# Raw x, W and lora_B loaded into the buffers of their low parts, a ring of 20 W chunks, and a re-ordered front

## The edit

Raw x now lands in the memory that the low part of x takes later (`x_raw` and `x_lo` share an address), and likewise raw W (`w_raw`, `w_lo`) and raw lora_B (`b_raw`, `b_lo`); VectorE subtracts in place. Exceptions are the six single chunks of W, which land in `res`, and the first pair of each later block, which lands in `w_first`, since its raw values are needed until the next pair is added. As the raw rings are gone, W's ring has 20 chunks (10 pairs). Loads of block 0 wait for nothing; a load of pair i waits until TensorE has used pair i-10 (the first pair of blocks 2 to 4: until the former content of `w_first` has been added). A pair is now the even and the odd rows of 256, so that a partition reads two neighbouring rows. `add_pair` stands ahead of `lo_w`. lora_B is one load. The places of the attention steps, products, spread, low-rank products, residual loads and the values of `AHEAD` are new, and at the boundary `lo_u` stands ahead of `sum_kernels`. The warm-up matmuls ahead of the first chunk are 4 of 128 columns and 8 of 438, in place of 6 of 438.

```diff
-RING = CHUNKS
-WRAW = 6
-WPAIRS = WRAW // 2
-XRAW = 4
+RING = 20
+RPAIRS = RING // 2
-PE_HIDDEN1, PE_HIDDEN2, PE_LOGITS, PE_TRANSPOSE, PE_SPREAD = 1, 3, 5, 9, 11
-ACT_GELU1, ACT_GELU2, ACT_EXP = 3, 5, 8
-DVE_MAX, DVE_NORM, DVE_DIAGONAL = 7, 8, 9
+PE_HIDDEN1, PE_HIDDEN2, PE_LOGITS, PE_TRANSPOSE, PE_SPREAD = 1, 2, 3, 6, 8
+ACT_GELU1, ACT_GELU2, ACT_EXP = 4, 5, 7
+DVE_MAX, DVE_NORM, DVE_DIAGONAL, DVE_COPIES = 6, 7, 8, 10
-AHEAD = [None, [1, 1, 1, 2, 2, 2, 3, 3], [3, 3, 3, 4, 4, 5, 5, 5], [5, 5, 6, 6, 6, 7, 7, 7]]
-WARM_UP = 6
-SPREAD0_AT, LOW_AT, HWT_AT, MIX0_AT = 1, 4, 9, [11, 12, 13, 14]
+EARLY = PAIRS + 4
+PRODUCTS_AFTER = {PAIRS: (0, 1), PAIRS + 1: (2, 3), PAIRS + 2: (4, 5), PAIRS + 3: (6, 7)}
+WSUM0_AFTER = PAIRS
+LORA_SPLIT = 4
+AHEAD = [None, [3, 3, 4, 4, 4, 5, 5, 6], [6, 6, 7, 7, 7, 7, 7, 7], [7, 7, 7, 7, 7, 7, 7, 7]]
+WARM_SMALL, WARM_UP = 4, 8
+SPREAD0_AT, LOW_AT, HWT_AT, MIX0_AT = 3, 5, 9, [11, 12, 13, 14]
...
+        def sb_pair(raw, low, shape):
+            at = -(-nc.sbuf_base // 32) * 32
+            ctx.enter_context(nc.sbuf_tensor(low + "_place", shape, F32))
+            return nc.alloc_sbuf_tensor_at(raw, shape, F32, offset=at), nc.alloc_sbuf_tensor_at(low, shape, F32R, offset=at)
...
+        def rows_of(src, u):
+            c0, c1 = chunks_of(u)
+            i = c0 % CHUNKS // 2 * 2
+            rows = src[i:i + 2, :, :].rearrange("c p n -> (c p) n").rearrange("(p j) n -> p j n", j=2)
+            return rows[:, c0 % 2:c0 % 2 + c1 - c0, :]
+        def w_land(u):
+            c0, c1 = chunks_of(u)
+            k, w, slot = c1 - c0, WIDTH[c0 // CHUNKS], c0 % RING
+            if u < SINGLES:
+                return res[:, c0:c1, 0:w]
+            if c0 % CHUNKS < 2:
+                return w_first[:, c0 % 2:c0 % 2 + k, 0:w]
+            return w_raw[:, slot:slot + k, 0:w]
...
             def load_pair(i):
-                sp.wait_ge(w_split, unit(2 * (i - WPAIRS)) + 1)
-                sp.wait_ge(wsum_added, sums_of(i - WPAIRS))
+                n, u = i // PAIRS, unit(2 * i)
+                if i % PAIRS == 0 and i > PAIRS:
+                    sp.wait_ge(wsum_added, sums_of(i - PAIRS + 1))
+                elif i >= RPAIRS:
+                    sp.wait_ge(chunk_used, 2 * (i - RPAIRS) + 2)
+                sp.dma_start(w_land(u), rows_of(w_tiles[n], u)).then_inc(w_pair_in[i % RPAIRS], 16)
...
-            for k in range(KERN // 2):
-                products(k)
-            hi_w(U0)
-            for k in range(KERN // 2, KERN):
-                products(k)
-            i = PAIRS
+            for i in range(PAIRS, EARLY):
+                hi_w(unit(2 * i))
+                for k in PRODUCTS_AFTER.get(i, ()):
+                    products(k)
+                if i == WSUM0_AFTER:
+                    hi_wsum(0)
+            i = EARLY - 1
...
                 if j == 0:
+                    lo_u(n - 1, 0)
+                    lo_u(n - 1, 2)
                     if n == 1:
                         sum_kernels()
-                    lo_u(n - 1, 0)
-                    lo_u(n - 1, 2)
```

More of the change, by code:

```diff
@@ L282, in _ @@
                 if i == LORA_AFTER:
-                    for p in range(LORA_PIECES):
-                        load_x(CHUNKS + p)
+                    sp.dma_start(b_raw[:, :], lora_b).then_inc(lora_in, 16)
                 if i == BIAS_AFTER:
@@ L316, in hi_x @@
                 raw, hi, _ = x_item(u)
-                c0, c1 = chunks_of(u)
-                for i in range(c0, c1):
-                    act.wait_ge(x_raw_in[i % XRAW], (i // XRAW + 1) * 16)
+                if u < U0:
+                    act.wait_ge(x_in[u], 16)
+                else:
+                    act.wait_ge(lora_in, 16)
                 copy(hi, raw).then_inc(x_hi_done, 1)
@@ L323, in hi_w @@
                 raw, hi, _ = w_item(u)
[L324 to L327, removed]
-                else:
-                    i = c0 // 2
-                    act.wait_ge(w_pair_in[i % WPAIRS], ((i - PAIRS) // WPAIRS + 1) * 16)
-                    act.wait_ge(chunk_used, c1 - RING)
+                if u < SINGLES:
+                    act.wait_ge(w_one_in[u], 16)
+                else:
+                    i = chunks_of(u)[0] // 2
+                    act.wait_ge(w_pair_in[i % RPAIRS], pair_loads(i) * 16)
+                    if i >= RPAIRS and i % PAIRS == 0:
+                        act.wait_ge(chunk_used, 2 * (i - RPAIRS) + 2)
                 copy(hi, raw).then_inc(w_hi_done, 1)
@@ L454, in add_pair @@
                     return
+                if 2 * i >= SINGLES:
+                    dve.wait_ge(w_pair_in[i % RPAIRS], pair_loads(i) * 16)
                 total = acc[:, :, 0:WIDTH[n]]
@@ L616, in _ @@
                     att_diagonal()
-                lo_x(u)
-                lo_w(u)
[L619 to L626, removed]
+                if u == DVE_COPIES:
+                    att_copies()
+                if u >= SINGLES:
+                    add_pair(chunks_of(u)[0] // 2)
+                if u == 0:
+                    lo_x(0)
+                lo_w(u)
+                if u >= 1:
+                    lo_x(u)
+                if u < SINGLES and u % 2:
+                    add_pair(u // 2)
+            for i in range(PAIRS, EARLY):
+                add_pair(i)
+                lo_w(unit(2 * i))
+                if i == WSUM0_AFTER:
+                    lo_wsum(0)
+            i = EARLY - 1
             for t in range(PAIRS, LAST * PAIRS):
@@ L760, in attention @@
                        start=True, stop=True).then_inc(att_mm, 1)
+            pe.wait_ge(ones_set, 1)
+            for i in range(WARM_SMALL):
+                mm(ps[:, 0, i % BATCH, 0:P], ones_r[:, :], ones_r[:, :], start=True, stop=True)
             pe.wait_ge(ones_set, 2)
```

93 lines of the change are left out of this document (40 added, 53 removed).

## The program it belongs to

```python
h = gelu(embedding @ W0 + b0); h = gelu(h @ W1 + b1)
att = softmax(h @ W2 + b2)                      # 8 weights for each batch
agg_w = einsum('bk,koi->boi', att, weight)      # a 128x128 mix of channels per batch
agg_b = att @ bias_k
y = einsum('boi,bih->boh', agg_w, x) + agg_b    # x is (32, 128, 2048)
base_out = einsum('bsd,od->bso', y, W_base) + b_base
weights = sparsemax(einsum('bsd,ed->bse', y, W_router) + b_router)    # 8 experts
h = einsum('bsd,edr->bser', y, lora_A)
expert_out = einsum('bser,bse,ero->bso', h, weights, lora_B)
return x + base_out + expert_out
```

## The kernel as it stood

| | before |
|---|---|
| median of 3 runs | 252.69 us (252.21 to 253.37) |
| profiled execution: its own time | 251.23 us |
| its span on core 0, first to last instruction | 249.4 us |
| spans of the 8 cores | 249.4, 245.9, 246.2, 249.3, 246.2, 248.8, 248.8, 246.2 us |
| TensorE busy / VectorE / ScalarE, of the span | 91% / 59% / 30% |
| DMA over the span | 33.44 MB, 134 GB/s |

### Profiler output for the unedited kernel

How to read it: one execution, slowest core, us unless ns; L and a number is a source line. 1 busy time by engine, 2 the same in 40 slices (tenths; PEclk the granted TensorE clock), 3 DMA queues, 4 the chain that set the end, 5 groups by cost and what they waited for, 6 DMA issues and landing times.

```text
span 249.4 us, 2869 instructions; the slowest of 8 cores (245.9 to 249.4 us)
## 1 busy us (share of the span) xinstructions
PE 228.1 (91%) x1123; PEld 212.1 (85%) x1123; DVE 147.3 (59%) x199; ACT 74.0 (30%) x116; POOL 1.2 (0%) x15
## 2 busy tenths in 40 slices
PE   4899699992399999999999999999999999999991
PEld 2798699981399999989999999999999999999980
DVE  1644888218766977799439597646655885400002
ACT  2634563694135022260133216023121401000000
POOL 1000000000000000000000000000000000000000
PEclk9999999998589999999999999999999999999999
DMA  5936987201973462477555594214644003100001
GB/s 135 289 110 212 291 232 230 78 3 9 333 271 110 148 214 59 117 214 216 142 144 146 154 282 133 83 66 145 215 119 170 0 28 116 38 0 36 3 36 36
DMA packets 20166, 33.44 MB, mean 134 GB/s; under 512 B 1712, under 2 KB 17336, under 8 KB 20024
## 3 DMA queue, kind: packets, MB, share of 16 engines
q1 hardware_dynamic: 18280, 30.62, 40.0%
q10 hardware_dynamic: 1872, 2.63, 3.2%
HBM read 29.05 MB, written 4.19 MB: 133 GB/s over the span
## 4 chain that ended last, share of the span: by engine, by line
PE 70%; DVE 9%; DMA 8%; ACT 8%; issue 1%; SPq 1%; ACTq 0%; DVEq 0%
PE ps L682 22%; PE ps L684 22%; PE ps L683 22%; DMA x_raw<-in_x_t 6%; ACT res L372 3%; DMA w_raw<-in_w_tiles 2%; DVE acc L460 2%; DVE x_lo L435 2%; PE ps L692 2%; ACT w_hi L313 2%; ACT x_hi L313 1%; DVE w_lo L435 1%; DVE res L520 1%; DVE res L600 1%; PE ps L716 1%
## 5 line engine op out<-in xcount | busy, mean ns | idle before, releaser
L682 PE MATMUL ps<-w_hi,x_hi 128*128 128x436 f32 (+1 forms) x316 | 116.0, 367 | 2.4 <-DVE w_lo L435 2.1
L684 PE MATMUL ps<-w_hi,x_lo 128*128 128x436 f32 (+1 forms) x316 | 115.0, 364 | 0.0
L683 PE MATMUL ps<-w_lo,x_hi 128*128 128x436 f32 (+1 forms) x316 | 114.8, 363 | 0.0
L682 PEld LDWEIGHTS ps<-w_hi,x_hi 128*128 128x128 f32 x316 | 60.3, 191 | 6.7 <-DVE w_lo L435 2.6
L683 PEld LDWEIGHTS ps<-w_lo,x_hi 128*128 128x128 f32 x316 | 60.3, 191 | 3.5
L684 PEld LDWEIGHTS ps<-w_hi,x_lo 128*128 128x128 f32 x316 | 60.0, 190 | 3.6
L435 DVE TENSOR_TENSOR w_lo<-w_raw,w_hi 128x872 fp32r<-128x872 f32 (+2 forms) x43 | 43.1, 1002 | 29.9 <-ACT w_hi L313 29.8
L313 ACT ACTIVATE w_hi<-w_raw 128x872 fp32r<-128x872 f32 (+2 forms) x43 | 37.2, 878 | 69.2 <-DVE res L600 33.6
L460 DVE TENSOR_TENSOR acc<-acc,w_raw 128x872 f32<-128x872 f32 (+1 forms) x30 | 31.9, 1063 | 0.0
L600 DVE TENSOR_TENSOR res<-ps,res 128x436 f32<-128x436 f32 (+3 forms) x21 | 11.5, 561 | 24.6 <-PE ps L684 24.1
L313 ACT ACTIVATE u_hi<-ps 128x876 fp32r<-128x876 f32 (+2 forms) x12 | 8.9, 775 | 41.1 <-PE ps L684 41.1
(11 more groups left out here) (92 smaller groups left out, 116.6 us busy)
## 6 DMA issues: line engine op xcount, KB each, us to landing
w_raw<-in_w_tiles SPq DMA_DIRECT2D x24, 436.0 KB, 4.2
x_raw<-in_x_t SPq DMA_DIRECT2D x16, 256.0 KB, 5.4
w_raw<-in_w_tiles SPq DMA_DIRECT2D x8, 438.0 KB, 4.8
w_raw<-in_w_tiles SPq DMA_DIRECT2D x15, 219.0 KB, 5.5
res<-in_x_rows SPq DMA_DIRECT2D x3, 872.0 KB, 7.8
out<-res SPq DMA_DIRECT2D x7, 218.0 KB, 2.7
x_raw<-in_lora_b SPq DMA_DIRECT2D x4, 256.0 KB, 5.9
bias_bc<-in_b_base SPq DMA_DIRECT2D x1, 1024.0 KB, 8.8
```

The costliest lines, as they stand in the source:

```text
L682: mm(dst, a_hi, m_hi, start=start, stop=False)
L683: mm(dst, a_hi, m_lo, start=False, stop=False)
L684: return mm(dst, a_lo, m_hi, start=False, stop=stop)
```

## Measured

The edit saved 5.4% of the run time.

The changed kernel takes 239.47 us (median of 4 runs, 238.77 to 239.77) against 253.03 us for the kernel before beside it (252.21 to 254.0). The ratio is 0.9459, with a 95% interval of 0.9417 to 0.950: 5.4% faster. The forecast was 238.2 us in a range of 235.4 to 242.5. The profiled execution took 239.31 us, on core 3 a span of 237.5; the other cores' spans go from 232.4 to 237.1.

The account below looks back on a forecast made before the run. TensorE, 91% busy in a span of 249.4 us, was taken as the bound. 251.23 - 2.14 - 0.17 - 8.98 - 2.06 - 0.5 = 237.4 us profiled, plus 0.8 to the median: 238.2 us, range 235.4 to 242.5.

Parts of the forecast that it names:

- The wait at the boundary: At 66.37 us W's sum's spread waits for block 0's low part; early loads and new order remove it: -8.98 us.
- the later spread or the new order alone would do: At block 0's end: either the spread behind chunk 3 or `u_lo` ahead of the kernel sums alone would avoid the wait.
- The clock behind that wait: Behind the spread, 66.37 to 70.83 us: without the pause 12 starts cost 2.4 us in place of 4.46, -2.06 us.
- Pair 8: Behind block 0's end: its split came 0.17 us late and would now be ready long before 50 us, -0.17 us.
- Chunk 6: At 27.04 us TensorE waits for x issued only once ring slots were freed; loads without slot waits remove it: -2.14 us.
- VectorE's chain in block 1: Chain up to block 2's entry, a chunk of slack spent: taken as 0, bounds -0.27 and +2.4 us; late-chain rival 0.1.
- The start: First 15 starts on core 0 at the low clock; the longer warm-up gains between 0 and -2.6 us, taken as -0.5.
- Double-size rows of a pair can only help this: Loads of block 0: the new row layout can only help their landing; nothing was taken for it.
- The profiled execution: Whole kernel: 251.23 us less the waits, the low clock and the start gives 237.4 us.
- From the profiled execution to the median: Whole kernel: the median was 1.46 us above the profiled execution; half of it, 0.8 us, was kept.
- The slower rival: Block 0 becomes bound by its loads, at 133 GB/s against 297 seen: 253 us or more, chance 0.03.
- The rival with the clock up everywhere: At the start: the clock is up at the first product on all cores, 236.1 us, chance 0.2.

Follow-up runs that it names:

- e3: Changed kernel with the old waits of the loads and the old order at the boundary both put back: 243.03 us, ratio 0.9643 to the kernel before.
- e10: Changed kernel with the old order at the boundary (kernel sums ahead of block 0's low part, earlier spread and low-rank products), repeated on another chip: 240.19 us, ratio 0.9563.
- e2: Changed kernel with the old waits of the loads put back, new buffers, row layout and new order kept: 242.1 us, ratio 0.9606.
- e12: e11 with 12 wide warm-up matmuls in place of 8 and one pair fewer split ahead of block 2's entry: 237.36 us, ratio 0.9442.
- e7: Changed kernel with a pair as two whole chunks again (rows of 1752 and 2048 bytes in place of 3504 and 4096): 237.95 us, ratio 0.9442.
- e11: Changed kernel with only chunks 0 to 5 of each block as whole chunks again, other pairs even and odd rows: 238.27 us, ratio 0.948.
- e1: Changed kernel with the old order at the boundary (kernel sums ahead of block 0's low part, earlier spread and low-rank products), first run: 243.43 us, ratio 0.9669.
- e4: Kernel before with only the new order at the boundary; loads, rings, products and splits ahead as before: 250.05 us, ratio 0.9918.
- e9: Changed kernel, unedited, as base on the chip of e10, e11 and e12: 239.26 us, ratio 0.9514 to the kernel before.
- e8: Changed kernel where SP's queue waits, behind the load of x chunk 0, until W chunk 0 has landed: 241.44 us, ratio 0.9566.

## Afterwards

### Why the prediction held, point by point

*The wait at the boundary* (-8.98 us) went and nothing took its place; the milestones from the end of the products on came within 0.6 us. Two misses ahead of them cancelled: the last x came 1.6 us later than summed, and ScalarE's way from there took 14.5 us in place of 15.7. The reason was put too far onto the loads. I took ScalarE's path from the last x and did not name its wait of 3.25 us for `mixb`; with the loads throttled again the products still end 4.0 us earlier than before, and most of the wait stays away (e3). My remark that the later spread or the new order alone would do took the kernel sums to begin behind the end of block 0, so with both undone the wait should be some 3 us; they begin at 48.36 us, when the products end, and it is 0.66 (e10).

*The clock behind that wait* (-2.06): on core 3 no low clock from 12 us to the last matmul. *Pair 8* (-0.17): gone. *Chunk 6* (-2.14): gone in the changed kernel. But its cause was put too simply: with the old waits of the loads in the new front (e2, e3) it does not come back. On core 3 of e3 the x of chunk 6 is issued at 14.39 us and not at 18.32, since ScalarE copies chunk 3 ahead of the first gelu (13.01 us) and no longer behind it (15.98 us). So the order of the front removes this wait even without the freed slots.

*VectorE's chain in block 1*: entered with 0, bounds -0.27 and +2.4; it measured +0.13 (0.40 against 0.27), and one pair fewer ahead removes it (e12).

*The start* is a step that failed on part of the cores. I took -0.5 us for the 15 starts up to full clock, and nothing for the layout ("Double-size rows of a pair can only help this"). The start behind these 15 stands at 12.17 us on core 3 against 12.70 on core 0 before, -0.53 as forecast; on core 7 it stands at 13.51, +0.81, the other sign. Core 7's last matmul stands at 231.55 against 244.19 on core 0 before, -12.64: -13.35 of the three waits and the clock, +0.81 of the start, +0.13 at block 2, and -0.23 that I can't place. On core 3, which set the time, it is 230.15, -14.04: -13.35, -0.53, +0.13, and -0.29 left. The gaps in the single chunks' rows cost about 1 us of the start (e7, e11), and the warm-up's full gain was had only by cores that were not the slowest.

*The profiled execution* was summed to 237.4 us and took 239.31. Most of these 1.9 us are in a term that I did not have. Core 3 has a longer way from its last matmul to the end, 237.5: 7.3 us against 5.2 on core 0 before. SP waits there for the last stores; first core 3, then core 0 of the same execution, then core 0 before:

```profile
SPq L97 <- DMA out<-res: 4.8, 1, 4.8
```

```profile
SPq L97 <- DMA out<-res: 2.7, 1, 2.7
```

```profile
SPq L91 <- DMA out<-res: 3.0, 1, 3.0
```

The way from the last matmul to the end varied before too, from 5.0 to 6.0 us between the cores, so my "nothing else in the trace varies from core to core" was wrong. It is not settled what makes one core's last store slow.

*From the profiled execution to the median* I added 0.8 us; it was 0.16. By luck this hid a part of the miss: 238.2 lies 1.3 us below the measured 239.47, where the sum itself was 1.9 too low.

The slower rival did not come: 264 to 344 GB/s were to be had, not 133. The rival with the clock up everywhere came on three cores of eight.

### What to carry to other kernels

When a wait is removed by two edits, check whether each alone covers the other, and put them back one at a time: here the old order costs 0.9 us with early loads, and the new order brings 0.8% without. Then put both back: here 7.4 of the 8.98 us stayed away, and by the traces what mattered more were places that I had not counted, above all that of a small copy for which a long row of products waits. Look at what a new layout does to the very first transfer, not to the mean rate: it is the only one with nothing ahead of it to hide behind. And compare a variant with its base on the same chip before believing a difference of 1 to 2%.

### What the runs showed of the hardware

- On the chip of e1 to e4 the granted clock fell to 0.81 in stretches of 6 to 25 us with TensorE busy all the time, nearly at the same moments on the two cores of a pair and at others on the next pair; from 80 us on it was 1.00 in e1 to e3 with TensorE as busy. On no kept trace of the other chips does a stretch of 0.81 show. The same kernel took 243.43 us there and 240.19 on another chip. Two lines of core 6 of e1 (columns as in rows 6):

```profile
54.00:56.00 2.00, 2.00 (x11) 1.95 (x10) 1.99 (x3) 1.40 (x2) 0.00 (x0) 0.81 0.00 0
...
60.00:62.00 2.00, 2.00 (x12) 1.91 (x11) 1.14 (x2) 2.00 (x3) 0.00 (x0) 1.00 0.95 301
```

  The Trainium skill (TensorE: Matmul & The Clock Gate, Part 1: The HAM clock gate) tells, beside the clock set by how busy TensorE has been, of a peak-current limit that takes a whole die to 13/16 of the clock and holds it while the load lasts. The value agrees (13/16 is 0.81); the four cores of a die did not fall together here, and the clock came back under load. That it is this limit is not shown.
- The granted clock of the profile can read 1.00 while the starts stand 0.37 us apart (core 7 of the changed kernel, 8 to 12 us); the distance of the starts decides.
- With rows of 4096 and 3504 bytes slices 3 to 8 average 322 GB/s, with rows of 2048 and 1752 bytes 308 (e7). At the start, single rows with gaps landed 1 to 1.5 us later (first products at 5.9 to 8.1 us in e9, 4.9 to 6.6 in e11).
- The first W chunk of a core, issued next to the first x chunk, is there at 5.0 to 7.2 us in the changed kernel, at 4.0 to 6.2 without gaps (e7), and at 4.6 to 6.1 with gaps and no load behind the two (e8).
